# Second layer's keys and values by folded weights from normalised rows, other banks and order, another way out of the first attention, and gates by tanh

### What is the reference?

```python
def _L0_ffn_ref(x, ...):                 # 8 experts, top 2, and 2 shared experts
    gates = xf @ rW + rb
    topk_vals, topk_idx = jax.lax.top_k(gates, 2)
    topk_probs = softmax(topk_vals)
    h = gelu(xf @ W1[e] + b1[e]); y = h @ W2[e] + b2[e]
    return shared.mean(axis=0) + sum_of_two_experts(topk_probs, y)

def _L1_attn_ref(x, Wq, Wk, Wv, Wo, W_down_kv, W_up_k, W_up_v):
    q = x @ Wq
    k = x @ Wk
    v = x @ Wv
    latent_kv = (k + v) @ W_down_kv          # 32 wide
    k_rec = latent_kv @ W_up_k
    v_rec = latent_kv @ W_up_v
    # heads, scores by decay, softmax, values
    return out @ Wo
```

### What does the change do?

- The products of layer 1's three weights (down, up for keys, up for values, with the sum of the key and value weights) are formed once, in three steps within attention 0 (`fold`, `folded`), and replace `wk1` and `wv1`. Keys and values are then single products from `hT`. The latent and its copies are gone.
- The steps of layer 1's projection have other banks (`BANKS1`) and another order; the values' copy moves from VectorE to ScalarE; chunk 2's first steps stand ahead of the last shared output; the clearing of banks 6 and 7 stands ahead of chunk 3's steps.
- The mark `attended` and the first group's rows are written inside the branch; expert 7's first load waits for attention 0's last product with values; the selectors are written in block 24.
- The gates' exponential becomes a tanh in block 16, followed by two VectorE operations; `fold_shared` moves from behind the blocks to block 8; three small activations stand ahead of stages.

```diff
+FOLD_AT = 6
+
+EARLY = 7
+
+LATE_SPREAD = 17
+
+FOLD_SHARED = 8
+GATES_AT = 16
+FIRST_COLLECT = BLOCKS[0][1] + RW + 1
...
+            if L == 0 and b == FOLD_AT:
+                steps += [("fold", i) for i in range(3)]
...
+                first = w_loaded if e < EARLY else w_last
+                load(row_e[:, 0:HID0], t["L0_ffn_W1"][e], first)
+                load(row_e[:, HID0:HID0 + KT0], t["L0_ffn_b1"][e].rearrange("(k p) -> p k", p=P), first)
                 load(row_e[:, HID0 + KT0:].rearrange("p (k d) -> p k d", k=KT0),
                      t["L0_ffn_W2"][e].rearrange("(k p) d -> p k d", p=P), w_loaded)
...
-            sp.wait_ge(attended, 1)
+
+            sp.wait_ge(av_done[0], NB * NT)
             for e in range(EARLY, E0):
                 expert(e)
+            sp.wait_ge(attended, 1)
...
+        BANKS1 = ((5, 6, 7, 6, 6, 7, 7), (5, 6, 7, 6, 6, 7, 7), (5, 6, 0, 1, 2, 0, 1), (4, 3, 3, 5, 2, 3, 5))
...
-                spread(wupst[:], wup1[:, 0, :], 32).then_inc(stacked[1], 1)
+                pool.wait_ge(w_folded, 1)
+                spread(wkst[:], wk1[:], P).then_inc(stacked[1], 1)
...
-            pool.wait_ge(w_loaded, 16 * 3 * E0)
+            pool.wait_ge(w_loaded, 16 * 3 * EARLY)
+            pool.wait_ge(w_last, 16 * 2)
             pool.wait_ge(attended, 1)
...
                 weights_of(b)
-                if LATE_SPREAD <= b < LATE_SPREAD + TC:
+                if LATE_SPREAD <= b < LATE_SPREAD + 2 * TC:
                     if b == LATE_SPREAD:
                         pool.wait_ge(slots_ready, 2)
-                    for k, a in late[2 * (b - LATE_SPREAD):2 * (b - LATE_SPREAD + 1)]:
-                        spread_rows(k, a)
+                    spread_rows(*late[b - LATE_SPREAD])
+                if b == FOLD_SHARED:
+                    fold_shared()
                 if b >= FIRST_COLLECT:
                     if b == FIRST_COLLECT:
                         pool.wait_ge(scattered, 16 * 2 * NT)
@@ -961,7 +980,6 @@
                     collect(*first[b - FIRST_COLLECT])
             for c, i in first[NBLK - FIRST_COLLECT:]:
                 collect(c, i)
-            fold_shared()
...
             def layer1_step(j, c):
 
-                if j == 2:
-                    ln_out(1, 0, c, 6)
-                elif j == 3:
-                    act.wait_ge(guard_psum, 2 * NC + 2 * c + 1)
-                    if c:
-                        act.wait_ge(nrm_psum, 2 * NC + 2 * c)
-                    a_.activation(sq_1[:, 0, :], bank(5), ACT.Square, scale=SCALE[1]).then_inc(sq_ready, 1)
-                    act.wait_ge(kv_psum, c + 1)
-                    a_.copy(kv32[:], bank(6)).then_inc(kv_read, 1)
-                elif j == 4:
-                    act.wait_ge(lat_psum, c + 1)
-                    a_.copy(lat[:, CW * c:CW * (c + 1)], ps[0:32, 5, :]).then_inc(lat_ready, 1)
-                elif j == 5:
-                    act.wait_ge(guard_psum, 2 * NC + 2 * c + 2)
-                    a_.activation(sq_1[:, 1, :], bank(6), ACT.Square).then_inc(sq_ready, 1)
+                lnb, qb, kb, vb, _, _ = BANKS1[c][1:]
+                if j == 0:
+                    ln_out(1, 0, c, lnb)
+                    return
+                if c >= 2:
+                    act.wait_ge(nrm_psum, 2 * NC + 2 * (c - 1))
+                act.wait_ge(guard_psum, 2 * NC + 2 * c + 1)
+                a_.activation(sq_1[:, c % 2, 0, :], bank(qb), ACT.Square, scale=SCALE[1]).then_inc(sq_ready, 1)
+                act.wait_ge(guard_psum, 2 * NC + 2 * c + 2)
+                a_.activation(sq_1[:, c % 2, 1, :], bank(kb), ACT.Square).then_inc(sq_ready, 1)
+                act.wait_ge(v_psum[1], c + 1)
+                a_.copy(vh[:, TC * c:TC * (c + 1), :, 0:DK], ps[:, vb, :].rearrange("p (t h d) -> p t h d", t=TC, h=H))\
+                 .then_inc(v_ready[1], 1)
...
+            a_.activation(cexp[:], ccol[:], ACT.Gelu)
             act.wait_ge(ld_ffn0, 16 * LD_FFN0)
             for b in range(NBLK):
+                if b == GATES_AT:
+                    act.wait_ge(gate_d, NC)
+                    a_.activation(gsm[:, :, 1], gsm[:, :, 0], ACT.Tanh, scale=-0.5).then_inc(gate_e, 1)
...
-            act.wait_ge(gate_d, NC)
-            a_.activation(gsm[:, :, 1], gsm[:, :, 0], ACT.Exp).then_inc(gate_e, 1)
...
                 if n in (4, 6):
-                    for j in range(2, 6):
+                    for j in range(2):
                         layer1_step(j, n // 2 - 2)
-            for c in range(NC - 2, NC):
-                for j in range(2, 6):
-                    layer1_step(j, c)
+                if n == 6:
+                    layer1_step(0, 2)
+            layer1_step(1, 2)
+            for j in range(2):
+                layer1_step(j, 3)
+
+            a_.activation(cexp[:], ccol[:], ACT.Exp)
             attend(1)
...
+            a_.activation(cexp[:], ccol[:], ACT.Sigmoid)
...
                 cols = slice(CW * c, CW * (c + 1))
-                if j == 2:
+                unit, lnb, qb, kb, vb, n0, n1 = BANKS1[c]
+                if j == 0:
                     if c:
                         pe.wait_ge(unit1_read, c + 1)
-                    ln_transpose(1, 0, c, 6)
+                        pe.wait_ge(v_ready[1], min(c, 2))
+                    ln_transpose(1, 0, c, lnb)
+                elif j == 1:
+                    pe.wait_ge(stacked[1], 1)
+                    pe.wait_ge(hT_ready, 2 * NC + c + 1)
+                    mm(bank(unit), wkst[:, 0:P], hT[:, cols], start=True, stop=True).then_inc(unit1_psum, 1)
+                elif j == 2:
+                    if c:
+                        pe.wait_ge(nrm_read, 2 * NC + min(2 * c, 4))
+                    if c == NC - 1:
+                        pe.wait_ge(unit1_read, c + 1)
+                    mm(bank(qb), wq1[:], hT[:, cols], start=True, stop=True).then_inc(guard_psum, 1)
+                    mm(bank(kb), wk1[:], hT[:, cols], start=True, stop=True).then_inc(guard_psum, 1)
                 elif j == 3:
-                    pe.wait_ge(hT_ready, 2 * NC + c + 1)
-                    if c:
+
+                    if c == NC - 1:
                         pe.wait_ge(v_ready[1], c)
-                    mm(bank(5), wq1[:], hT[:, cols], start=True, stop=True).then_inc(guard_psum, 1)
-                    mm(bank(6), wk1[:], hT[:, cols], start=True, stop=False)
-                    mm(bank(6), wv1[:], hT[:, cols], start=False, stop=True).then_inc(kv_psum, 1)
+                        values1(c)
+                        guard1(c, 0)
+                    elif c == NC - 2:
+                        values1(c)
+                        guard1(c, 0)
+                    else:
+                        guard1(c, 0)
+                        pe.wait_ge(sq_ready, 2 * NC + 2 * c + 2)
+                        values1(c)
                 elif j == 4:
-                    pe.wait_ge(kv_read, c + 1)
-                    pe.wait_ge(sq_ready, 2 * NC + 2 * c + 1)
-                    mm(ps[0:32, 5, :], wdn1[:], kv32[:], start=True, stop=True).then_inc(lat_psum, 1)
-                elif j == 5:
-                    pe.wait_ge(lat_ready, c + 1)
-                    mm(bank(6), wup1[:, 0, :], lat[:, cols], start=True, stop=True).then_inc(guard_psum, 1)
-                    for k in range(TC):
-                        last = mm(ps[:, 5, P * k:P * (k + 1)], lat[:, CW * c + P * k:CW * c + P * (k + 1)],
-                                  wup1[:, 1, :], start=True, stop=True)
-                    last.then_inc(v_psum[1], 1)
-                elif j == 6:
-                    pe.wait_ge(stacked[1], 1)
-                    pe.wait_ge(sq_ready, 2 * NC + 2 * c + 2)
-                    mm(bank(6), wupst[:, 0:P], lat[:, cols], start=True, stop=True).then_inc(unit1_psum, 1)
-                    norms(1, c, 7, [0])
-                elif j == 7:
                     if c == 0:
-                        pe.wait_ge(unit1_read, 1)
+                        pe.wait_ge(v_ready[1], 1)
                         mm(bank(6), wqst[:, 0:P], hT[:, cols], start=True, stop=True).then_inc(unit1_psum, 1)
-                    norms(1, c, 7, [1])
+                    if c < 2:
+                        pe.wait_ge(nrm_read, 2 * NC + 2 * c + 1)
+                    guard1(c, 1)
...
+            def values1(c):
+                for k in range(TC):
+                    last = mm(ps[:, BANKS1[c][4], P * k:P * (k + 1)], hT[:, CW * c + P * k:CW * c + P * (k + 1)], wv1[:],
+                              start=True, stop=True)
+                last.then_inc(v_psum[1], 1)
+
+            def guard1(c, u):
+                pe.wait_ge(sq_ready, 2 * NC + 2 * c + u + 1)
+                mm(bank(BANKS1[c][5 + u]), headones[:], sq_1[:, c % 2, u, :], start=True, stop=True).then_inc(nrm_psum, 1)
...
+            def fold(step, w):
+
+                b = w.bank[step]
+                aux_free(0, step, w)
+                if step[1] == 0:
+                    pe.wait_ge(ld_att1, 16 * 7)
```

(182 more changed lines are left out.)

22 lines of the change are left out of this document (8 added, 14 removed).

### What did one profiled run look like?

One profiled execution on the slowest core, in us unless ns is written; L12 is line 12 of the kernel. 1 busy time (PEld: TensorE's weight loads), 2 busy tenths in 40 slices (PEclk: granted clock), 3 DMA queues, 4 the chain that ended last, 5 costly groups with the idle time before them and its releaser, 6 DMA issues.

```text
span 1423.9 us, 21713 instructions
## 1 busy us (share of the span) xinstructions
PE 1243.7 (87%) x8430; PEld 463.2 (33%) x8435; DVE 602.5 (42%) x1515; ACT 1088.5 (76%) x1023; POOL 149.7 (11%) x175
## 2 busy tenths in 40 slices
PE   5799999999999996989987578899999999998885
PEld 3322222222222222988654222222222222222422
DVE  6545444335435422521344566624324322332457
ACT  2499999999999994446321178899999999999362
POOL 2230000000000420247220000000000000000120
PEclk8799999999999997999988679999999999999998
DMA  2112502121120322122000100000000000000001
GB/s 68 44 46 68 175 31 89 60 60 60 60 78 14 113 79 68 49 70 61 16 17 1 36 0 1 1 1 1 1 1 1 1 1 1 1 1 1 1 1 30
DMA packets 62739, 50.15 MB, mean 35 GB/s; under 512 B 14237, under 2 KB 60024, under 8 KB 62632
## 3 DMA queue, kind: packets, MB, share of 16 engines
q1 hardware_dynamic: 60584, 44.50, 10.3%
q0 software_dynamic: 2048, 4.20, 1.0%
HBM read 39.41 MB, written 9.27 MB: 34 GB/s over the span
## 4 chain that ended last, share of the span: by engine, by line
PE 57%; ACT 15%; issue 13%; DVE 12%; POOL 1%; DMA 1%; SPq 0%; DVEq 0%; POOLq 0%; ACTq 0%
PE ps L1414 20%; ACT sb_pr L1065 14%; PE ps L1394 12%; PE ps L1553 3%; PE ps L1562 3%; PE ps L1308 2%; PE ps L1586 2%; PE ps L1572 2%; DVE sb_pr L2095 2%; DVE sb_yb L1831 2%; DVE ps L2102 1%; PE ps L1692 1%; PE ps L1316 1%; DVE sb_hib L1811 1%; PE ps L1302 1%
## 5 line engine op out<-in xcount | busy, mean ns | idle before, releaser
L1065 ACT ACTIVATE sb_pr<-ps 128x1536 f32<-128x1536 f32 (+1 forms) x684 | 934.1, 1502 | 58.1 <-PE ps L1394 52.5
L1414 PE MATMUL ps<-sb_pr,sb_vh 128*9 128x512 f32 x3072 | 408.2, 604 | 1.5 <-DVE sb_pr L2095 1.3
L1394 PE MATMUL ps<-sb_qst,sb_kst 32*128 32x512 f32 (+3 forms) x1664 | 274.6, 478 | 37.2 <-ACT sb_pr L1065 27.5
L1394 PEld LDWEIGHTS ps<-sb_qst,sb_kst 32*128 32x128 f32 x1664 | 109.5, 185 | 389.1 <-ACT sb_pr L1065 348.4
L2095 DVE TENSOR_TENSOR sb_pr<-sb_pr,sb_tb 128x1024 f32<-128x1024 f32 (+7 forms) x108 | 111.1, 1063 | 78.9 <-ACT sb_pr L1065 77.5
L1414 PE MATMUL ps<-sb_pr,sb_vlo 128*9 128x512 f32 x1024 | 136.0, 603 | 2.6 <-DVE sb_pr L2095 2.5
L1394 PE MATMUL ps<-sb_qst,sb_kB 32*128 32x512 f32 (+3 forms) x576 | 103.3, 471 | 22.8 <-ACT sb_pr L1065 22.4
L2102 DVE TENSOR_TENSOR ps<-ps,sb_dtri 128x384 f32<-128x384 f32 (+2 forms) x128 | 52.1, 430 | 115.9 <-PE ps L1394 115.9
L1116 ACT ACTIVATE sb_hb<-ps,sb_wring 128x128 f32<-128x128 f32 x184 | 52.5, 368 | 52.6 <-PE ps L1553 52.5
L1394 PEld LDWEIGHTS ps<-sb_qst,sb_kB 32*128 32x128 f32 x576 | 41.2, 187 | 154.6 <-ACT sb_pr L1065 140.0
L2108 DVE COPY sb_ot<-ps 128x512 f32<-128x512 f32 x32 | 22.1, 691 | 154.7 <-PE ps L1414 154.7
(11 more groups left out here) (308 smaller groups left out, 1094.5 us busy)
## 6 DMA issues: line engine op xcount, KB each, us to landing
sb_tb<-relrows SPq DMA_DIRECT2D x32, 768.0 KB
sb_wres<-in_L_ffn_W_dram SPq DMA_DIRECT2D x16, 256.0 KB, 6.0
hs<-sb_zrow SPq DMA_DIRECT2D x1, 2944.0 KB, 15.3
ys<-sb_ysb SPq DMA_DIRECT2D x46, 64.0 KB, 1.5
sb_xn<-hs SPq DMA_DIRECT2D x5, 256.0 KB, 2.8
sb_hsb<-hs SPq DMA_DIRECT2D x5, 256.0 KB, 4.6
sb_x<-in_L_attn_x_dram SPq DMA_DIRECT2D x4, 256.0 KB, 4.2
sb_w<-in_L_ffn_sW_dram SPq DMA_DIRECT2D x4, 256.0 KB, 5.3
```

Source lines behind the costliest of these rows:

```text
L1065: a_.activation(probs(L, lo, hi), ps[:, b:b + hi - lo, :], ACT.Exp).then_inc(exp_done[L], 1)
L1394: last = mm(ps[:, n % (SL * SLOTS), lo:hi], keys(v, g)[part, P * kb:P * (kb + 1)], qst[part, b % 2, v, lo:hi], start=True, stop=True)
L1414: last = mm(ps[32 * h:32 * h + VM, 6 + b % 2, :], v_[:, kb, GH * g + h, 0:VM], probs(L, GH * t + h, GH * t + h + 1)[:, 0, :], start=(kb == ...
```

### How long did it take before?

| quantity | value |
|---|---|
| median of 3 runs | 1430.3 us (1429.69 to 1434.21) |
| the profiled execution | 1425.6 us, span 1423.9 us |
| granted TensorE clock, mean | 0.951 |
| busy: PE, ACT, DVE, POOL | 1243.7, 1088.5, 602.5, 149.7 us |
| TensorE's granted clock, 560 to 570 us and 760 to 770 us | 0.50, 0.50 |
| TensorE busy in 720 to 740 and in 790 to 820 us | 16.5 of 20, 15.3 of 30 us |
| chunk 1 of layer 1: its transpose starts, the next shared product starts | 748.80, 765.18 us |
| VectorE sums and normalises chunk 3 | 781.59 to 789.47 us |

### Did it help?

The kernel now needs 2.8% less time.

The changed kernel takes 1387.97 us (median of 4 runs, 1383.83 to 1393.32) against 1432.26 us for the kernel before, measured with it: a ratio of 0.972, 95% interval 0.969 to 0.974. That is 44.3 us less by the medians; the profiled executions, 1425.6 and 1389.49 us, differ by only 36.1 us.

The account below looks back on a forecast made before the run. The two attentions, left as they are, take most of the time; gains come where TensorE waits in serial chains between stages. Savings 8 + 1 + 17 + 16 + 1 - 1 = 42 us give 1388 us, range 1379 to 1399.

Parts of the forecast that it names:

- The three seams: TensorE's serial waits between stages: out of attention 0 (8 us), shared experts (1 us), layer 1's projections (17 + 16 us).
- Way out of attention 0: Attention 0's exit to first expert matmul: earlier load of expert 7's weights saves 6 us, higher clock 2 more.
- those 6 us: Out of attention 0: from issue of expert 7's load to the first expert matmul, taken to stay 6 us.
- The clock's 2 us: After attention 0's exit: 2 us more saved if the clock stays higher.
- Block stage and shared experts: At the shared experts, folded-weights wait (1.7 us) and gates' work go: 2 us, 1 net of possible tanh table loads.
- The slower rival: Shared weights' fold (over 5 us) and gates starve the ring, attentions stretch 25 us each: 1436 us; slower, chance 0.02.
- Chunks 0 and 1: Layer 1's projections: each chunk's chain on TensorE falls to about 8.5 us, saving 8.5 us each.
- The last two chunks: Last output to attention 1's first scores: 38.8 us falls to 21, 17 saved, less 1 for chunk 2's early keys.
- The 1 us for chunk 2's keys ahead of the last output: Layer 1's projections: cost of 1 us for putting chunk 2's keys ahead, taken off the 17 us.
- Exit of attention 1 and folding: Exit of attention 1 gains 1 us by an earlier table load; three small folding steps in attention 0 cost 1.

### Why the prediction held, and which of its terms did not

The measured 1388 us is the predicted 1388 us, but to the microsecond that is luck. The forecast gain of 42 us was a sum of terms, two of them well off in opposite directions; the seams that the forecast named give 40.2 us in the profiled pair, and the medians 44.3. The three seams and the way of the gain hold.

**Main cause.** The gain comes mainly from layer 1's keys and values by single products with folded weights: of the 44 us by the medians, 22 came when only the folded weights were kept, with the banks and the values' copy on ScalarE that go with them (1406.7 us against 1428.8 for the kernel before). Putting back the way out of attention 0 alone gave 1396.8 us and putting back the order of layer 1's projection alone 1395.4, 8.8 and 7.4 us above the changed kernel's 1388.0; that one was measured apart from them, but a variant measured beside them whose reordering gained nothing took 1388.6. In the trace, the stretch from VectorE's sum of chunk 1 to attention 1's flag fell from 103.3 to 75.0 us. With the order put back it was 82.2, with order and banks put back 85.35 us: 7.2 us belong to the order, 3.2 to the banks with the clearing of banks 6 and 7 and the place of the values' products, and 18 to folding with what it allows. TensorE's busy and idle time in the stretch separates them further. It was busy 75.0 us and idle 28.3 in the kernel before, busy 56.9 and idle 28.4 with folded weights and the old order and banks, busy 56.8 and idle 18.3 in the changed kernel. So folding took away TensorE's own products and left its idle time as it was; order and banks took away 10 us of idle time.

The larger part of folding's 18 us, 11.4 us, lies in the last lap, from the sum of chunk 3 (36.8 us before, 25.4 with order and banks put back), and most of that at chunk 3 itself. There, between the eviction of the transposed rows and the first key operation of VectorE, stood seven groups of products (queries, keys, values, the product to 32 rows, and three from its result), 10.9 us (the two query products took 2.08 us here and 1.13 at chunk 2, at a mean granted clock of 0.67 in the lap), and two copies with their gaps, 1.3 us. With folded weights one group of 2.1 us stands there. So of the 10.1 us saved 8.9 are products and 1.2 are hand-overs. At chunk 2 the same shortening gave only 2.0 us, because there VectorE's sum and normalisation of chunk 3 ends later than TensorE's chain does (VectorE began the keys 9.9 us into the lap before, 7.9 us after). The query, key and value products that now stand behind the key product, the move of the values' copy to ScalarE and the lower clock were not tried apart from folding.

**Way out of attention 0: forecast 6 us of waiting and 2 of clock, measured 8.5 of waiting and none of clock.** The last copy to the first expert matmul went from 13.0 to 4.5 us; with the old exit put back it was 14.25. The expert load is now asked for as soon as the last product with the values ends (551.37), where that was 6.4 us after it (556.17); and from there to the matmul it is 4.5 us and no longer 6.6, as the last load's wait is 2.55 us and not 4.18 and one issue of 0.44 us is gone. The forecast had kept those 6 us as they were. The clock's 2 us did not come: over the first 44.1 us from the first expert matmul the mean granted clock was 0.89 before and 0.88 after. The first ten microseconds rose from 0.53 to 0.83, but from 575.9 to 585.9, behind a wait of 2.9 us, it was 0.66, where the kernel before had 1.00 in the same place of the stage. The 2.81 us behind VectorE's branch are off the path. The Trainium skill ("Runtime: NRT & Kernel Launch", instruction fetch mechanics) says that a taken branch out of the prefetched pages makes the engine fetch its target first; the traces have an unexplained 2.81 and 2.78 us at this place, which fit, but no run here isolates the fetch.

**Block stage and shared experts: forecast 1 us, 4.1 in the trace.** This term was mis-sized. The forecast charged two table loads for the tanh among the blocks. The trace shows none there: the tanh ran in 0.25 us between two Gelu groups. It is the old exponential that had cost two, 1.28 us each, ahead of the first shared eviction, and both are gone. The Trainium skill ("ScalarE: Activation LUTs", what a table load costs) gives 1283 ns for each and a drain of about 1380 ns beside it; the trace agrees with 1283 ns and shows no such drain (the load at 671.25 stands directly behind an eviction, and the exponential starts at 672.54, when the load ends). From the first shared product to VectorE's sum of chunk 0 it is 24.4 us, where it was 27.4: TensorE's waits of 0.8 us for the eviction behind the loads and of 1.7 us for the folded shared weights are gone. The blocks themselves gave 1.1 us. Three waits of 1.0 us between their products are missing, and one of 2.9 us ahead of the transposes at 575.54 is new. Gates, shared weights' fold and scatters were not tried apart from each other.

**The slower rival: not seen.** It had the shared weights' fold and the gates starve the ring of expert weights and both attentions stretch by 25 us each. With the fold in block 8 TensorE never waits for the ring between the blocks, attention 0 ended 1.6 us later, and from attention 1's flag to the first contraction copy it is 507.4 us, where it was 508.3. Its own terms, 5, 25 and 25 us on 1388, would give 1443 us and not the 1436 it names.

**Chunks 0 and 1: forecast 8.5 us each, measured 5.9 and 4.9.** This is the step that failed. It counted TensorE's and ScalarE's steps and took VectorE's work to run beside them at no cost. VectorE sums and normalises the next chunk (8 us) and then forms this chunk's key versions and norm maximum (4.6 us), 12.6 us in a row behind the shared output, and TensorE waits 2.4 us for the last and, in the second lap, 4.5 us for the key versions. Nor did the forecast see that chunk 2's transposes, placed between chunk 1 and the last hidden product, need that same work first. With the key versions ahead of the sum the stretch was 75.1 us, with one wait of 9.2 us in place of the two: the first lap fell from 27.8 to 23.6 us, and the second rose from 27.9 to 32.2, as chunk 2's rows came later. Whether the first lap's part can be kept without the second's was not tried. With chunk 2's transposes moved behind the hidden product the middle lap would, by an estimate that takes off the time of its slower products (3 x 1.73 us), have become shorter by only 0.6 us.

**The last two chunks: forecast 17 us less 1, 17.5 in the trace.** The lap from the sum of chunk 3 to the flag is 19.4 us; it was 36.8. The 1 us for chunk 2's keys ahead of the last output falls into the lap before.

**Exit of attention 1 and folding: forecast +1 and -1.** The exit gave nothing. ScalarE's first sigmoid work no longer has the table load in front, but from the last copy of attention 1's result to the first contraction copy it is 7.2 us in both kernels (1319.55 to 1326.75, 1279.38 to 1286.59): the load (1322.06 to 1323.34) had run beside TensorE's products and transposes. 0.9 us are gained at the other end, between the flag and the first scores, where the kernel before had a clearing of PSUM of 0.92 us on the path. Up to the end of attention 0 the changed execution is 1.6 us longer; the seven profiled executions with folding in them end it between 549.6 and 553.0 us, against 549.75 in the one of before, so the cost of folding is not resolved.

**What the profile alone would have misled on.** The profiled pair differs by 36.1 us, the medians by 44.3. The last stage, whose code and work are the same, took 101.1 against 97.2 us; from 1303.82 on the changed execution had a granted clock of 0.85, where that of before had 0.92 in the same work.

### What carries over to other kernels?

Folding weights pays for its products where they stand ahead of what the next engine waits for: here 8.9 us of products and 1.2 us of hand-overs at one chunk. It pays less where another engine ends later, as at the chunk before it with 2.0 us. When TensorE's chain is shortened, add up the other engine's work between the same two releases (here 12.6 us of VectorE): it can become the limit, and a reordering has to be judged over all the laps that it touches. A table load off the path gives nothing when it is moved: read first whether anything waits for it. A gate's exponential written as a tanh spared two loads where it stands between Gelu calls.

### What did the runs show of the hardware?

- Moving four transposes changed the granted clock of work far behind them. With chunk 2's transposes moved, TensorE stood idle for 3.0 us, then ran one norm product and four transposes, waited about 1 us and ran the key product, and its granted clock over the next 15.9 us of unbroken work was 0.57. In three of four groups the same 16 products took 3.71 instead of 1.98 us, and the stretch was 4.5 us longer (79.5 against 75.0). The changed kernel had a wait of 4.5 us in the same lap, but then ran four transposes, eight wide products and the key product before the shared output, at a granted clock of 0.66, and had the full 2.4 GHz for the output. Which of the two differences decides was not tried.
- A Tanh between Gelu activations loaded no table: 0.25 us for 128 x 16 values, with Gelu groups directly ahead and behind.
